# Moving token products, the front norm and the probabilities' transposes to other slots of a software-pipelined transformer block

### Which function is being tuned?

```python
def reference(x, txt, ...):
    h = _L0_tok_ref(x, W, b, cls_token, pos_embedding, gamma, beta)   # patches @ W + b, cls, + pos, norm
    h = jnp.concatenate([h, txt], axis=1)                             # 32 x 69 x 256
    h = h + _L0_attn_ref(_layernorm(h, axis=-1), Wq, Wk, Wv, Wo, rel_bias_table)
    h = h + _L0_ffn_ref(_layernorm(h, axis=-1), gate_w, Wu, Wv, Wo)
    return h
# attention: q,k,v = x@Wq, x@Wk, x@Wv; softmax(q k^T * scale + bias) v @ Wo
# ffn: logits = x@gate_w; top-2 softmax weights; silu(x@Wu) * (x@Wv) @ Wo of the two chosen experts
```

### Which lines change?

The token products of a tile move from slot 1 to slot 6 of the body before, for one tile further ahead, and their statistics and gamma/beta rows move from slots 1 and 2 to slots 6 and 7. The front norm's statistics move from slot 3 to slot 4, its shift and rows from slot 4 to slot 5. On TensorE the transposes of the probabilities move from behind `first` to directly behind the context products, and ScalarE's copy of them from behind `first` and the exponentials to directly behind the copy of the context. In slot 1 the transposes `xb` of the expert part's normed rows come before `yback`; in slot 5 `woa` 0 comes between `xf` and `q`, `k`. For the last group the four `v` results get a buffer each, and GpSimd's gating of that group waits until the gates are whole. SyncE's loads and stores are put in an order that fits.

```diff
-    tok = [("tok", b + 2, 0)] if 1 <= b < XTILES - 2 else []
-    early_tok = [("tok", 2, 0)] if b < 0 else []
+    tok = [("tok", b + 3, 0)] if b + 3 < XTILES else []
+    xb = [("xb", k, 0), ("xb", k, 1)]
...
-        1: (qk + [("yback", k - 1, 0), ("yback", k - 1, 1)], tok + v[:1] + [("xb", k, 0), ("xb", k, 1)] + v[1:]),
+        1: (qk + xb, [("yback", k - 1, 0), ("yback", k - 1, 1)] + v),
...
-        5: (v + xf + qk, [("woa", a, 0)]),
-        6: (qk, v + [("woa", a, 1)]),
-        7: (qk + early_tok, v[:1] + [("wob", a, 0)] + v[1:] + [("wob", a, 1)]),
+        5: (v + xf + [("woa", a, 0)] + qk, []),
+        6: (qk, v[:1] + tok + v[1:] + [("woa", a, 1)]),
+        7: (qk, v[:1] + [("wob", a, 0)] + v[1:] + [("wob", a, 1)]),
...
-        ffn_v = aT
+        ffn_v = [[aT[:, i % 2, :] if i < 2 or g < LAST else wo_part[:, i % 2, :] for i in range(FT)] for g in range(GROUPS)]
@@ tensor
                     if alive(m):
                         context(m)
+                    if alive(m + 1):
+                        probs_transposed(m + 1)
                     for j in first:
                         dense(*j)
-                    if alive(m + 1):
-                        probs_transposed(m + 1)
                     for j in second:
                         dense(*j)
@@ scalar
-                    if front and n == 4:
+                    if front and n == 5 and b >= 0:
                         rows_front(b + 1, b + 2)
                     if alive(m):
                         act.wait_ge(ctx_done, m + 1)
                         act.copy(ctxT[0][:, m % PAIRS, :], psC[:, 0, 0:COLS]).then_inc(ctx_hi, 1)
+                    if alive(m + 1):
+                        act.wait_ge(probsT_done, m + 2)
+                        at_least(act, ctx_done, m + 1)
+                        act.copy(PT[:], psT[0:S, :, 0:COLS]).then_inc(probsT_ready, 1)
...
                     if waiting:
                         exp(m + 2)
-                    if alive(m + 1):
-                        act.wait_ge(probsT_done, m + 2)
-                        at_least(act, ctx_done, m + 1)
-                        act.copy(PT[:], psT[0:S, :, 0:COLS]).then_inc(probsT_ready, 1)
@@ vector
-                    if front and n == 4:
+                    if front and n == 5 and b >= 0:
                         shift_of("front", b + 1)
                         rows_text()
...
-                    if front and n == 3:
-                        front_stats(b + 1, (tile,))
+                    if front and n == 4:
+                        front_stats(b + 1, (b + 2,))
...
-                    if front and n == 1:
-                        tok_stats(tile)
-                    if front and n == 2:
-                        tok_gamma_rows(tile)
-                        tok_beta_rows(tile)
+                    if ahead and n == 6:
+                        tok_stats(b + 3)
+                    if ahead and n == 7:
+                        tok_gamma_rows(b + 3)
+                        tok_beta_rows(b + 3)
@@ gpsimd
-                    if front and n == 3:
+                    if front and n == 4:
                         power("front", b + 1)
...
             power("back", LAST)
+            pool.wait_ge(gate_whole, LAST + 1)
             for t in range(FT):
                 gating(LAST, t)
```

More of the change, by code:

```diff
@@ L399, in _ @@
             load_piece(5)
+            store_tok(2)
             for b in range(0, GROUPS + 1):
+                if b + 3 < XTILES:
+                    load_x(b + 3)
+                    load_pos(b + 3)
                 if 0 <= b - 2:
@@ L414, in _ @@
                         load_piece(i)
-                if b + 3 < XTILES:
-                    load_x(b + 3)
-                    load_pos(b + 3)
                 if b == 0:
@@ L420, in _ @@
                     load_piece(10)
-                if b + 2 < XTILES:
-                    store_tok(b + 2)
                 if b == 0:
@@ L425, in _ @@
                     load_piece(12)
-                if b + 2 < GROUPS:
-                    load_text(b + 2)
                 if b == 0:
@@ L431, in _ @@
                     spread_gates(b - 1)
+                if b + 2 < GROUPS:
+                    load_text(b + 2)
+                if b + 3 < XTILES:
+                    store_tok(b + 3)
             for t in range(TILES):
@@ L725, in dense @@
                 elif kind == "v":
-                    if i >= 2:
+                    if i >= 2 and g < LAST:
                         act.wait_ge(gated, g * FT + i - 1)
-                    act.copy(ffn_v[:, i % 2, :], ps[:, 0:COLS]).then_inc(taken[job.bank], 1)
+                    act.copy(ffn_v[g][i], ps[:, 0:COLS]).then_inc(taken[job.bank], 1)
                 elif kind == "wT":
@@ L1107, in _ @@
             cls_gamma_rows()
+            dve.wait_ge(text_loaded, 16)
+            dve.bn_stats(w["st"][:, 2, :], text[:])
             cls_beta_rows()
-            cls_normal_rows()
             dense("tok", 0, 0)
             tok_stats(0)
-            dve.wait_ge(text_loaded, 16)
-            dve.bn_stats(w["st"][:, 2, :], text[:])
+            cls_normal_rows()
             tok_gamma_rows(0)
@@ L1153, in _ @@
                 back, front = 0 <= b - 1 < GROUPS, b + 1 < GROUPS
-                tile = b + 2
+                ahead = b + 3 < XTILES
                 for n in SLOTS_OF[b]:
@@ L1238, in gating @@
                     pool.wait_ge(taken[job.bank], job.before + 1)
-                pool.tensor_tensor(act_f[:, t, :], act_f[:, t, :], ffn_v[:, t % 2, :], ALU.mult).then_inc(gated, 1)
+                pool.tensor_tensor(act_f[:, t, :], act_f[:, t, :], ffn_v[g][t], ALU.mult).then_inc(gated, 1)
             def low_part(g, t):
@@ L1305, in _ @@
                         power("back", b - 1)
-                    if front and n == 1:
-                        tok_power(b + 2)
+                    if b + 3 < XTILES and n == 5:
+                        add_bias(b + 3)
+                    if b + 3 < XTILES and n == 6:
+                        tok_power(b + 3)
                     if back and n == 2:
@@ L1316, in _ @@
                         low_part(b - 1, 1)
-                    if n == 6 and b + 3 < XTILES:
-                        add_bias(b + 3)
             power("back", LAST)
+            pool.wait_ge(gate_whole, LAST + 1)
             for t in range(FT):
```

### What did one profiled run look like?

How to read it: one execution, slowest core, us unless ns; L and a number is a source line. 1 busy time by engine, 2 the same in 40 slices (tenths; PEclk the granted TensorE clock), 3 DMA queues, 4 the chain that set the end, 5 groups by cost and what they waited for, 6 DMA issues and landing times.

```text
span 547.7 us, 13794 instructions
## 1 busy us (share of the span) xinstructions
PE 509.0 (93%) x5464; PEld 471.9 (86%) x5464; DVE 334.7 (61%) x807; ACT 290.5 (53%) x698; POOL 232.5 (42%) x240
## 2 busy tenths in 40 slices
PE   8798899988999899998999989998999989999995
PEld 6787789878999789997999879997899978999885
DVE  2867856694565745666555855657556765556473
ACT  2366664645554555456545556544555465566532
POOL 3255543353633446335452436325463354524511
PEclk9999899999999999999999999999999999999999
DMA  7523220202002110112002020030100110010100
GB/s 248 157 72 118 63 86 2 77 12 53 1 4 89 40 25 1 40 61 53 2 1 81 22 53 1 2 90 23 42 1 15 49 44 2 1 42 4 43 21 22
DMA packets 17005, 24.16 MB, mean 44 GB/s; under 512 B 1715, under 2 KB 13326, under 8 KB 16910
## 3 DMA queue, kind: packets, MB, share of 16 engines
q1 hardware_dynamic: 16696, 22.82, 14.4%
q10 hardware_dynamic: 246, 0.46, 0.3%
HBM read 19.74 MB, written 4.58 MB: 44 GB/s over the span
## 4 chain that ended last, share of the span: by engine, by line
PE 66%; DVE 17%; issue 5%; POOL 5%; ACT 5%; DMA 1%; ACTq 0%; DVEq 0%; POOLq 0%
PE psD L440 16%; PE psD L442 12%; PE psD L441 12%; PE psS L553 6%; PE psC L573 5%; PE psT L563 4%; POOL prob L1291 3%; PE psD L481 3%; PE psD L457 2%; DVE sm L1197 2%; DVE mx L1177 2%; DVE prob L1172 2%; DVE act_f L905 1%; ACT th L724 1%; DMA aT<-pos 1%
## 5 line engine op out<-in xcount | busy, mean ns | idle before, releaser
L440 PE MATMUL psD<-XT_hi,Wqkv_hi 128*128 128x276 f32 x384 | 123.6, 322 | 19.1 <-DVE act_f L905 11.6
L1302 POOL TENSOR_TENSOR prob<-prob,rc 69x552 f32<-69x552 f32 x64 | 78.5, 1226 | 137.0 <-DVE rc L1199 137.0
L1291 POOL TENSOR_TENSOR prob<-prob,mx 69x552 f32<-69x552 f32 x64 | 75.9, 1186 | 115.1 <-DVE mx L1177 115.1
L442 PE MATMUL psD<-XT_hi,Wqkv_lo 128*128 128x276 f32 x384 | 112.0, 292 | 0.0
L441 PE MATMUL psD<-XT_lo,Wqkv_hi 128*128 128x276 f32 x384 | 111.4, 290 | 0.0
L440 PEld LDWEIGHTS psD<-XT_hi,Wqkv_hi 128*128 128x128 f32 x384 | 72.9, 190 | 29.6 <-DVE act_f L905 14.5
L441 PEld LDWEIGHTS psD<-XT_lo,Wqkv_hi 128*128 128x128 f32 x384 | 72.8, 190 | 0.0
L442 PEld LDWEIGHTS psD<-XT_hi,Wqkv_lo 128*128 128x128 f32 x384 | 72.4, 189 | 0.0
L1197 DVE TENSOR_REDUCE sm<-prob 69x8 f32<-69x552 f32 x64 | 46.0, 719 | 41.9 <-ACT prob L747 41.9
L1172 DVE TENSOR_TENSOR prob<-psS,bias 69x552 f32<-69x552 f32 x64 | 46.4, 725 | 40.6 <-PE psS L553 40.6
L747 ACT ACTIVATE prob<-prob 69x552 f32<-69x552 f32 x64 | 42.6, 666 | 39.0 <-POOL prob L1291 38.8
(11 more groups left out here) (223 smaller groups left out, 1130.1 us busy)
## 6 DMA issues: line engine op xcount, KB each, us to landing
gate_rows<-spread SPq DMA_DIRECT2D x14, 276.0 KB, 4.1
xt<-xp SPq DMA_DIRECT2D x9, 384.0 KB, 6.8
out<-gate_rows SPq DMA_DIRECT2D x7, 276.0 KB
stage<-wqkv SPq DMA_DIRECT2D x5, 384.0 KB, 4.0
h_res<-h SPq DMA_DIRECT2D x4, 276.0 KB
xt<-h SPq DMA_DIRECT2D x4, 276.0 KB
pos_rows<-posx SPq DMA_DIRECT2D x8, 128.0 KB, 6.9
text<-txt SPq DMA_DIRECT2D x8, 128.0 KB, 2.3
```

Source lines behind the costliest of these rows:

```text
L440: pe.matmul(out_ap, w[0], x[0], start=first, stop=False)
L442: return pe.matmul(out_ap, w[1], x[0], start=False, stop=last)
L1291: pool.tensor_tensor(pr[:], pr[:], mx[m % 2][:].unsqueeze(2).to_broadcast((S, 2 * GB, S)), ALU.subtract).then_inc(shifted, 1)
L1302: pool.tensor_tensor(pr[:], pr[:], rc[m % 2][:].unsqueeze(2).to_broadcast((S, 2 * GB, S)), ALU.mult).then_inc(probs_ready, 1)
```

### What were the times without the change?

| | |
|---|---|
| median of 3 runs | 548.83 us (548.62 to 551.25) |
| profiled execution, its own time | 549.43 us |
| its span in the profile | 547.7 us |
| granted TensorE clock, mean | 0.995 |
| TensorE matmul busy | 509.0 us (93%) |
| VectorE busy | 334.7 us (61%) |
| ScalarE busy | 290.5 us (53%) |
| GpSimd busy | 232.5 us (42%) |
| chain that ended last | PE 66%, DVE 17%, issue 5%, POOL 5%, ACT 5% |
| one body in the middle: scores of slot 1 at 222.81 us and again at 287.03 us | 64.2 us |

### Did it help?

New time over old: 1.0216, so slower.

| | before | after |
|---|---|---|
| median | 549.54 us (4 runs, 548.62 to 551.25) | 563.75 us (4 runs, 557.26 to 568.89) |
| ratio | | 1.0216, 95% interval 1.0121 to 1.031 |
| span of the profiled execution | 547.7 us | 561.0 us |
| granted TensorE clock, mean | 0.995 | 0.979 |
| VectorE busy | 334.7 us | 321.5 us |

The kernel became slower by 2.2%. Its runs spread with the granted clock: 557.26 us at a mean of 0.987, 562.71 us at 0.979, 564.80 us at 0.973, 568.89 us at 0.963. Runs in the slow state (568.89 us here) are left out of the ratios, of the medians in the experiments and of the differences between kernels, for which the changed kernel counts as 562.71 us.

A forecast was written before the change was run, and what follows sets the result against it. TensorE was taken to pace the kernel, busy 509.0 of 547.7 us. Gains of 3 us from the bodies and 1 us each from fewer changes, gating and body 0's short slots sum to 6 us: 543 us, range 535.5 to 550.

The forecast's parts named there:

- What is saved: Slots 3 to 5: TensorE's waits for PSUM banks emptied by VectorE mostly go, saving 2.7 us per body.
- Slot 1: Slot 1: `xb` stands behind the exponentials without token products to cover it, 1.3 us of new wait per body.
- The middle bodies: Each body saves 2.7 us and pays about 2.3 us, some 0.4 us, times 7: 3 us gained.
- The price of the transposes: Slot 4: transposes come about 1.6 us sooner while probabilities still queue behind the ranking, 1 us lost per body.
- The short slots of body 0: Short slots of body 0: a gain of another 1 us.
- The end: Last group: its freer gating gains 1 us.
- The last term: Slots 2 and 5: fewer changes between transposes and products, 0.1 to 0.2 us per body, make 1 us of gain.
- The slower case: Most slots: transposes wait for the softmax, a further 1.2 us per body, giving 551 to 553 us; slower 0.14.

### Why was the prediction wrong?

The forecast was 543 us, 1% faster; the kernel takes 563.75 us, 2.2% slower. The main cause is one part of the change, the transposes of the probabilities directly behind the context products. With this part alone put back the kernel takes 542.08 us, 1.2% faster than before; with this part alone added to the kernel before, that takes 561.18 us, 2.4% slower. The transposes cost some 20 us inside the change, about 8 us of them at the two ends (put back there alone: 554.26 us) and 12 us in the middle. Against the forecast gain of 6 us, the 13.3 us lost between the profiled executions lie thus, the moved token tile taken out: 6.1 us in body 0, where 1 us of gain was forecast, 2.3 us at the end, where 1 us of gain was forecast, 2.1 us in all slots between, where 3 us of gain were forecast, and 2.8 us up to body 0.

- **What is saved: right.** The prediction said that moving token rows, text rows and `woa` would end most of the waits for VectorE in slots 3 to 5. They fell from 11.6 and 6.1 us to 0.4 and 0.2 us, and slots 3, 4 and 5 of a middle body from 7.44, 8.20 and 7.99 us to 6.40, 7.19 and 7.53 us. With the transposes put back these slots are 3.7 us shorter than before, so the saving of 2.7 us per body was put too low.
- **Slot 1: right in kind, a little small.** The prediction put 1.3 us per body on the `xb` transposes, which wait behind the exponentials without token products to cover them. The slot takes 8.09 us where it took 6.38 us without token products, so 1.7 us. With `yback` first again the kernel took 550.16 us, so this is the second largest cost of the change, some 11 us, and it was in the sum with 9 us.
- **The middle bodies: right as a sum, by luck.** Forecast 0.4 us saved per body, measured 0.74 us (64.20 to 63.46), because saving and prices were all put too low. The price of the transposes was sought in slot 4 alone (1 us), where they wait for the softmax. That wait is 0.43 us. The move is also larger than the 1.6 us that the prediction named: in the trace before, the place directly behind the context is at 313.53 us and the transposes are at 317.42 us, 3.9 us later. In all they cost 1.8 us, in slots 0, 1, 4 and 5 by 0.38, 0.44, 0.54 and 0.50 us, with small differences in the others. The 1.3 us of slots 0, 1 and 5 are a cost that the prediction did not have: in their old place the transposes ran while a result that the next job needed was being taken from its bank. In slot 5, for example, the scores of the next slot now follow k at once and wait 0.53 us for its copy.
- **The short slots of body 0: the step that failed.** The prediction counted them as a gain of 1 us. They have no expert part, so a slot is 5.1 us of TensorE in the old order, and the softmax of a pair does not fit between two transposes. The chain of waits shows a ring of 6.1 us: transposes 0.73, then q and k or ScalarE's copies and weight rounding, exponentials 0.67, sum and reciprocal 0.95, GpSimd's multiply 1.72. Since the exponentials stand behind k's copy on ScalarE and k behind the transposes on TensorE, each pair's softmax waits for the transposes of the pair before. ScalarE's part of the ring shows it: GpSimd's subtraction was done at 64.12 us (63.01 and 1.11 us of work) and the exponentials began at 65.15 us. In the old order k comes before the transposes and no ring closes. Body 0 is 5.7 us longer than with the transposes put back (60.4 against 54.7 us). Taking the weight rounding (0.83 us) out of ScalarE's part of the ring did not shorten it, since TensorE's part is as long. The Trainium skill, page TensorE: Matmul & The Clock Gate, section "Architectural detail: the array is 16× 32×32, not 1× 128×128", says that ScalarE and VectorE take their work strictly in order; the wait of 1.03 us with the input ready agrees.
- **The end: sign wrong.** The last group's gating was to gain 1 us; the part from slot 5 of the last body on became 2.3 us longer (40.2 to 42.5 us), since the transposes of the last pair, with little work in front of them, wait 2.6 us where they waited 0.9 us, and a stretch at half clock follows (0.87 from 520 to 530 us). With the transposes put back it is 40.6 us, so the gating gained nothing that shows. The last term, 1 us for fewer changes between transposes and products, was measured by no run.
- **The clock: left out.** In body 0 of the profiled execution TensorE ran three times at the lower of its two levels, 1.2 GHz in place of 2.4 GHz, where the kernel before did once (granted clock 0.83 from 40 to 60 us and 0.91 from 60 to 80 us). No single wait there was longer than 1.33 us. Filling the waits with useless transposes brought the clock back to 0.91 and 1.00 and left body 0 at 60.1 us, and the kernel with the transposes put back has that same clock and a body 0 of 54.7 us: the ring sets the length there. Elsewhere the time goes with the clock: the four runs, from 557 to 569 us, stand in the order of their mean clock, 0.987 to 0.963. The Trainium skill, same page, section "A second HAM failure mode: psum-queue depth-cycling", tells of a kernel whose TensorE idles briefly and often between groups of products and so swings between its two levels; the trace of body 0 agrees, with waits of 0.49 to 1.33 us in each of six slots. In a middle body, with four waits of 0.4 to 0.8 us, the clock stayed at 1.00 (291.4 to 354.8 us).
- **The slower case: named, too small.** The prediction's way to slower was that the transposes wait for the softmax in most slots, at 551 to 553 us and a chance of 0.14. The move was the right culprit, but the way was priced per body of the middle, where these waits are 0.4 us and most of the cost is another, and not at the ends.

The 2.8 us up to body 0 are no part of the cause: in this execution the first 24 token products took 7.99 us against 5.80 us, and two later kernels that begin in the same way reached body 0 at 34.2 and 34.1 us, sooner than the kernel before did (35.4 us).

### What carries over to other kernels?

A job that waits for a long chain through other engines belongs behind work that does not depend on it: ask for each in-order queue whether what feeds the next turn of the chain now stands behind this job, and add up the ring. Do this for the shortest stage of a pipeline and for its last one, not for the full stage alone: there the ring and not the busy engine sets the length. A block of independent work in the middle of a slot also pays by hiding the emptying of banks before and after it (1.3 us per body here), which no list of waits shows until it is moved.

### What did the runs show of the hardware?

TensorE's clock fell without any long wait. In a run of the kernel with the transposes put back at the ends only, it fell at 236 us in a body like all others, whose waits up to there were 0.8, 0.7 and 0.2 us:

```profile
236.00:250.00 14.00, 13.95 (x90) 13.44 (x91) 3.55 (x10) 3.71 (x10) 1.73 (x2) 0.51 0.17 51
```

This one stretch made its body 69.9 us long in place of 63.8 us in the changed kernel, whose profile shows full clock there. In the 4 us before it fell TensorE was busy for 2.61 us, with the two larger of these waits in them; the same two waits stand in every other middle body of that run, and no fall follows them there. Why it fell here stays open and carries no part of the explanation. GpSimd's multiply (69x552) took 1.72 us in body 0, where VectorE rounded weights (0.90 us) at the same time, and 1.10 to 1.24 us in the kernel before's middle bodies. With the transposes put back it took 1.72 us there too, so it is no difference between the two orders; that share of the ring was not taken apart.
